# A graph layer's down projection: two tiles seeded and evicted by ScalarE in place of three added by VectorE

**Profiler page.** The page is one execution under the profiler, slowest core; times in us unless marked ns, Lnnn a source line. Parts: engine busy times, 40 slices in busy tenths (PEclk is TensorE's granted clock), DMA queues, the critical chain, the costliest instruction groups (busy, mean ns, idle before and its releaser), DMA issues.

```text
span 709.4 us, 11725 instructions
## 1 busy us (share of the span) xinstructions
PE 690.3 (97%) x3794; PEld 351.4 (50%) x3794; DVE 553.9 (78%) x1039; ACT 283.4 (40%) x478; POOL 349.1 (49%) x443
## 2 busy tenths in 40 slices
PE   5999999999999999999999999999999999999996
PEld 3454455544555544566654444444444444446752
DVE  7988888887666788886898765869877779766866
ACT  5355456774445466555333334521000000008541
POOL 3777767998666878775265440011111111114227
PEclk9999999999999999999999999999999999999999
DMA  9825423573000000000000006054322122100507
GB/s 344 267 61 119 88 56 88 179 238 120 0 0 0 1 1 1 1 0 1 1 1 0 1 1 237 1 179 74 109 68 65 53 72 62 35 12 1 105 1 289
DMA packets 51749, 52.02 MB, mean 73 GB/s; under 512 B 35459, under 2 KB 36491, under 8 KB 51697
## 3 DMA queue, kind: packets, MB, share of 16 engines
q1 hardware_dynamic: 51696, 51.35, 24.4%
HBM read 37.96 MB, written 5.12 MB: 61 GB/s over the span
## 4 chain that ended last, share of the span: by engine, by line
PE 74%; DVE 12%; issue 4%; POOL 3%; DMA 2%; ACT 1%; DVEq 1%; POOLq 1%; SPq 0%
PE bank L659 16%; PE bank L909 13%; PE bank L852 12%; PE bank L785 12%; PE bank L740 11%; PE bank L963 4%; DVE mem L1392 3%; DVE counts L1522 2%; PE bank L641 2%; DVE mem L1685 2%; PE bank L991 2%; POOL hot_src L514 2%; PE bank L844 1%; DMA mem<-in_x 1%; DMA mem<-in_L_mix_bo 1%
## 5 line engine op out<-in xcount | busy, mean ns | idle before, releaser
L659 PE MATMUL bank<-mem 128*128 128x512 f16 x960 | 222.1, 380 | 0.8 <-DMA mem<-mem 0.7
L514 POOL TENSOR_SCALAR hot_src<-iota_p,src_col 125x128 bf16<-125x128 bf16 x252 | 190.5, 770 | 14.5 <-issue 14.5
L659 PEld LDWEIGHTS bank<-mem 128*128 128x128 f16 (+1 forms) x960 | 90.0, 98 | 96.3 <-issue 2.7
L1522 DVE TENSOR_TENSOR counts<-bank,counts 128x120 f32 x328 | 92.3, 282 | 47.3 <-PE bank L641 7.6
L909 PE MATMUL bank<-mem 128*128 128x512 f16 (+1 forms) x504 | 105.5, 369 | 0.0
L740 PE MATMUL bank<-mem 128*128 128x512 f16 (+2 forms) x576 | 105.1, 340 | 0.0
L785 PE MATMUL bank<-mem 128*128 128x512 f16 x420 | 92.3, 380 | 0.0
L852 PE MATMUL bank<-mem 128*128 128x512 f16 x400 | 88.0, 380 | 0.3 <-DVE mem L1852 0.3
L909 PEld LDWEIGHTS bank<-mem 128*128 128x128 f16 x504 | 49.3, 98 | 53.7 <-issue 0.3
L740 PEld LDWEIGHTS bank<-mem 128*128 128x128 f16 (+1 forms) x576 | 55.3, 98 | 41.3
L598 POOL TENSOR_TENSOR cols<-cols 128x1 f32<-128x1 f32 x10 | 5.5, 554 | 138.9 <-DVE cols L1879 138.9
(11 more groups left out here) (196 smaller groups left out, 880.3 us busy)
## 6 DMA issues: line engine op xcount, KB each, us to landing
mem<-in_x SPq DMA_DIRECT2D x18, 512.0 KB, 3.9
out_x<-mem SPq DMA_DIRECT2D x9, 512.0 KB
mem<-in_L_mix_Wk SPq DMA_DIRECT2D x4, 1024.0 KB, 9.7
mem<-in_L_mix_Wv SPq DMA_DIRECT2D x4, 1024.0 KB, 8.3
mem<-in_L_mix_Wq SPq DMA_DIRECT2D x4, 1024.0 KB, 5.0
mem<-in_L_gnn_W SPq DMA_DIRECT2D x4, 1024.0 KB, 7.5
mem<-in_L_mix_Wo SPq DMA_DIRECT2D x4, 1024.0 KB, 6.3
mem<-in_L_ffn_w_down SPq DMA_DIRECT2D x4, 352.0 KB, 3.1
```

The costliest lines, as they stand in the source:

```text
L514: pool.tensor_scalar(hot_src[0:EC, i, c, :], iota_p[0:EC, :], src_col[0:EC, i, c:c + 1], None, ALU.is_equal).then_inc(S["hot_src_ready"], 1)
L659: last = pe.matmul(o[:, :], xT[:, a * K + k, bass.ds(t * P, P)], w16[i][:, k, b, :], start=(at == 0 and not seeded), stop=(at == len(parts ...
L1522: dve.tensor_tensor(window, agg[i][:, k * WC:(k + 1) * WC], window, ALU.add).then_inc(S["adj_added"], 1)
```

**Old kernel.**

| what | value |
|---|---|
| median of 3 runs (lowest, highest) | 712.16 us (711.29, 712.34) |
| the profiled execution's own time, and its span | 711.18 us, 709.4 us |
| busy over the span: PE, DVE, ACT, POOL | 690.3, 553.9, 283.4, 349.1 us |
| granted TensorE clock, mean | 0.998 of full speed |
| first matmul of the down stage (L991) | 686.75 us |
| GpSimd's seven additions (L615) | 689.16 to 704.63 us |
| VectorE's last eviction (L1983) ends | 705.24 us |

**Computes.**

```python
def reference(x, src, dst, ...):                  # x: 1250 x 1024, f32
    xn = _layernorm(x)
    x = x + gnn(xn, src, dst) + mix(xn)
    x = x + ffn(_layernorm(x))
    return x

def ffn(x, clip_x, clip_down, w_gate, w_up, w_down):   # hidden width 352
    xq = _act_fake_quant(x, clip_x[0])
    gate = jnp.einsum('bsh,ih->bsi', xq, _weight_fake_quant(w_gate))
    up = jnp.einsum('bsh,ih->bsi', xq, _weight_fake_quant(w_up))
    h = _act_fake_quant(jax.nn.silu(gate) * up, clip_down[0])
    return jnp.einsum('bsi,hi->bsh', h, _weight_fake_quant(w_down))
```

**Patch.** Two tiles, 5 and 9, use the split weights in place of 3, 6 and 9. For each of their halves ScalarE first writes x / `s_d` into the PSUM bank (the seed, by the new column `s_inv`), TensorE accumulates on it, and ScalarE evicts it with the scale `s_d`. The other eight tiles are evicted by VectorE with both scales. The additions of x are GpSimd's, except tile 3's, which VectorE does whole after tile 4's evictions, and columns 320 to 1,023 of tile 7, which it does after tile 8's. The last tile is stored in two halves. Two semaphores go: `m_prev` becomes part of `m_ready`, and `silu_table` is dropped.

```diff
-Y_SPLIT, Y_SHARED, Y_DVE = (3, 6, 9), 8, 704
-Y_ON_POOL = [t for t in range(T) if t not in Y_SPLIT]
+Y_SPLIT, Y_DVE_FROM = (5, 9), {3: 0, 7: 320}
+Y_SCALED = [t for t in range(T) if t not in Y_SPLIT]
+Y_ON_POOL = [t for t in Y_SCALED if Y_DVE_FROM.get(t) != 0]
+Y_ADD_AFTER = {4: 3, 8: 7}
...
+        def moved(t, n):
+
+            return 2 * Y_SCALED.index(t) + n + 1
...
             for t in range(T):
-                rows = LAST if t == T - 1 else P
+                if t == T - 1:
+                    for n in range(2):
+                        half = slice(n * HALF, (n + 1) * HALF)
+                        sp.wait_ge(SC["y_act"], 2 * Y_SPLIT.index(t) + n + 1)
+                        sp.dma_start(out[P * t:P * t + LAST, half], x2[0:LAST, t, half]).then_inc(SC["stored"], 16)
+                    continue
                 if t in Y_SPLIT:
-                    sp.wait_ge(SC["y_moved"], 2 * t + 2)
-                else:
-                    if t == Y_SHARED:
-                        sp.wait_ge(SC["y_dve"], 1)
+                    sp.wait_ge(SC["y_act"], 2 * Y_SPLIT.index(t) + 2)
+                if t in Y_DVE_FROM:
+                    sp.wait_ge(SC["y_dve"], list(Y_DVE_FROM).index(t) + 1)
+                if t in Y_ON_POOL:
                     sp.wait_ge(SC["y_pool"], Y_ON_POOL.index(t) + 1)
-                sp.dma_start(out[P * t:P * t + rows, :], x2[0:rows, t, :]).then_inc(SC["stored"], 16)
-            sp.wait_ge(SC["stored"], 16 * T)
+                sp.dma_start(out[P * t:P * (t + 1), :], x2[:, t, :]).then_inc(SC["stored"], 16)
+            sp.wait_ge(SC["stored"], 16 * (T + 1))
...
             for t in Y_ON_POOL:
-                pool.wait_ge(SC["y_moved"], 2 * t + 2)
+                pool.wait_ge(SC["y_moved"], moved(t, 1))
                 pool.wait_ge(S["consts"], 3)
-                s = slice(Y_DVE if t == Y_SHARED else 0, D)
+                s = slice(0, Y_DVE_FROM.get(t, D))
                 pool.tensor_tensor(x2[:, t, s], x2[:, t, s], y_t[t % 4][:, s], ALU.add).then_inc(SC["y_pool"], 1)
...
                 for n in range(2):
-                    if t >= 4:
-                        pe.wait_ge(SC["y_moved"], 2 * t + n - 7)
+                    if t in Y_SPLIT:
+                        pe.wait_ge(SC["y_seed"], 2 * Y_SPLIT.index(t) + n + 1)
+                    elif t >= 4:
+                        pe.wait_ge(SC["y_moved"], moved(t - 4, n))
...
+            def y_seeds(t):
+
+                act.wait_ge(SC["h_rs"], 2)
+                for n in range(2):
+                    if t - 4 in Y_SPLIT:
+                        act.wait_ge(SC["y_act"], 2 * Y_SPLIT.index(t - 4) + n + 1)
+                    else:
+                        act.wait_ge(SC["y_moved"], moved(t - 4, n))
+                    act.activation(y_bank[2 * (t % 4) + n][:, :], x2[:, t, n * HALF:(n + 1) * HALF], ACT.Copy,
+                                   scale=s_inv).then_inc(SC["y_seed"], 1)
+
+            def y_out(t):
+
+                for n in range(2):
+                    act.wait_ge(SC["y_full"], 2 * t + n + 1)
+                    act.activation(x2[:, t, n * HALF:(n + 1) * HALF], y_bank[2 * (t % 4) + n][:, :], ACT.Copy,
+                                   scale=s_d).then_inc(SC["y_act"], 1)
...
                 act.activation(hq[:, :, c0:c0 + w], h8[:, :, c0:c0 + w], ACT.Copy).then_inc(SC["hq"], 1)
+                if i == 2:
+                    y_seeds(Y_SPLIT[0])
+            y_out(Y_SPLIT[0])
+            y_seeds(Y_SPLIT[1])
+            y_out(Y_SPLIT[1])
...
+            dve.reciprocal(s_inv, s_d).then_inc(SC["h_rs"], 1)
             dve.wait_ge(SC["wd_lo"], FB)
-            for t in range(T):
-                if t not in Y_SPLIT and t - 4 in Y_ON_POOL:
+            for t in Y_SCALED:
+                if t - 4 in Y_ON_POOL:
                     dve.wait_ge(SC["y_pool"], Y_ON_POOL.index(t - 4) + 1)
+                if t - 4 in Y_DVE_FROM:
+                    dve.wait_ge(SC["y_dve"], list(Y_DVE_FROM).index(t - 4) + 1)
                 for n in range(2):
                     half = slice(n * HALF, (n + 1) * HALF)
                     dve.wait_ge(SC["y_full"], 2 * t + n + 1)
-                    if t in Y_SPLIT:
-                        dve.scalar_tensor_tensor(x2[:, t, half], y_bank[2 * (t % 4) + n][:, :], s_d, x2[:, t, half], ALU.mult,
-                                                 ALU.add).then_inc(SC["y_moved"], 1)
-                    else:
-                        dve.scalar_tensor_tensor(y_t[t % 4][:, half], y_bank[2 * (t % 4) + n][:, :], s_d, d_row[:, half],
-                                                 ALU.mult, ALU.mult).then_inc(SC["y_moved"], 1)
-                if t == Y_SHARED:
-                    dve.wait_ge(SC["y_moved"], 2 * t + 2)
-                    dve.tensor_tensor(x2[:, t, 0:Y_DVE], x2[:, t, 0:Y_DVE], y_t[t % 4][:, 0:Y_DVE], ALU.add).then_inc(SC["y_dve"], 1)
+                    dve.scalar_tensor_tensor(y_t[t % 4][:, half], y_bank[2 * (t % 4) + n][:, :], s_d, d_row[:, half],
+                                             ALU.mult, ALU.mult).then_inc(SC["y_moved"], 1)
+                if t in Y_ADD_AFTER:
+                    a = Y_ADD_AFTER[t]
+                    s = slice(Y_DVE_FROM[a], D)
+                    dve.wait_ge(SC["y_moved"], moved(a, 1))
+                    dve.tensor_tensor(x2[:, a, s], x2[:, a, s], y_t[a % 4][:, s], ALU.add).then_inc(SC["y_dve"], 1)
```

More of the change, by code:

```diff
@@ L201, in gps_layer @@
         ln_rstd, ln_shift, xn_scale, xn_shift = ln[:, 0:T], ln[:, T:2 * T], xn[:, 0:T], xn[:, T:2 * T]
-        mx, m_col, ones, s_d, rs_d, max_inv, x_scale = col(T), col(), col(), col(), col(), col(), col()
+        mx, m_col, ones, s_d, s_inv, rs_d, max_inv, x_scale = col(T), col(), col(), col(), col(), col(), col(), col()
         x_ends, x_dev, dev = col(6), col(6), col()
@@ L223, in gps_layer @@
         SF = sems("raw_in0", "raw_in1", "wq_ready", "w16_ready", "wT_in0", "wT_in1", "diag", "drow_full")
-        SC = sems("clip_in", "c_step", "m_prev", "m_ready", "m_all", "exp", "silu_table", "h_max", "h_rs", "h_8", "hq_first", "d_row", "gus", "xn_columns", "affine", "q_ready", "xln", "xlnT_full",
-                  "xlnT", "xq_first", "qT_in0", "qT_in1", "qT_in2", "qT_in3", "gate_full", "silu", "up_moved", "hq", "y_full", "y_moved", "y_dve", "y_pool", "wd_scaled", "wd_hi", "wd_lo", "stored")
+        SC = sems("clip_in", "c_step", "m_ready", "m_all", "exp", "h_max", "h_rs", "h_8", "hq_first", "d_row", "gus", "xn_columns", "affine", "q_ready", "xln", "xlnT_full",
+                  "xlnT", "xq_first", "qT_in0", "qT_in1", "qT_in2", "qT_in3", "gate_full", "silu", "up_moved", "hq", "y_full", "y_moved", "y_seed", "y_act", "y_dve", "y_pool", "wd_scaled", "wd_hi", "wd_lo", "stored")
         def over_tiles(tile):
@@ L914, in tile_b @@
                         pe.wait_ge(SC["d_row"], 2)
-                        pe.wait_ge(SC["m_prev"], 1)
+                        pe.wait_ge(SC["m_ready"], 1)
                         pe.matmul(bank[2][:, 0:P], ones_m, max_diag[:, 0, :], start=True, stop=True)
@@ L941, in _ @@
             keep_busy(3)
-            pe.wait_ge(SC["m_ready"], 1)
+            pe.wait_ge(SC["m_ready"], 2)
             pe.matmul(bank[2][:, P:P + LAST], ones_m[0:LAST, :], max_diag[0:LAST, 1, 0:LAST], start=True,
@@ L972, in _ @@
             keep_busy(6)
-            pe.wait_ge(SC["m_ready"], 2)
+            pe.wait_ge(SC["m_ready"], 3)
             pe.matmul(bank[2][:, 0:P], ones_m, max_diag[:, 0, :], start=True, stop=True).then_inc(SC["m_all"], 1)
@@ L991, in _ @@
                             last = pe.matmul(y_bank[2 * (t % 4) + n][:, :], hq[0:r, b, t * P:(t + 1) * P],
-                                             w[0:r, b, n * HALF:(n + 1) * HALF], start=(b == 0 and w is weights[0]),
-                                             stop=(b == FB - 1 and w is weights[-1]))
+                                             w[0:r, b, n * HALF:(n + 1) * HALF],
+                                             start=(b == 0 and t not in Y_SPLIT),
+                                             stop=(b == FB - 1 and w is weights[-1]), skip_group_check=t in Y_SPLIT)
                     last.then_inc(SC["y_full"], 1)
@@ L1300, in _ @@
                 act.activation(wd_half[0][0:n, b, :], wd_scaled[b][0:n, :], ACT.Copy).then_inc(SC["wd_hi"], 1)
-            act.activation(clip[:, 7:8], clip[:, 6:7], ACT.Silu).then_inc(SC["silu_table"], 1)
+            act.activation(clip[:, 3:4], clip[:, 6:7], ACT.Silu)
             def affine(t):
@@ L1897, in tile_b @@
                     step(dve.tensor_reduce(m_col, mx[:, 0:T - 1], AX.X, ALU.max))
-                    dve.tensor_scalar(max_diag[:, 0, :], ident[:, :], m_col, None, ALU.mult).then_inc(SC["m_prev"], 1)
+                    dve.tensor_scalar(max_diag[:, 0, :], ident[:, :], m_col, None, ALU.mult).then_inc(SC["m_ready"], 1)
             over_tiles(tile_b)
```

**Forecast.** The prediction took GpSimd's additions, then tile 8's store and tile 9's two behind it, to bound the end. GpSimd's 1.08 us and the extra issue moved it 1.1 to 1.4 us, giving 713.4 us, range 711.9 to 714.2.

**Effect.** About level: a run takes 0.12% more time than it did.

The changed kernel takes 712.34 us (median of 22 runs, 711.63 to 713.54); the kernel before, on the same chips, 711.63 us (22 runs, 710.86 to 712.67). The ratio is 1.0012 with a 95% interval of 1.0007 to 1.0018: slower by 0.5 to 1.3 us of 711.6.

The account below looks back on a forecast made before the run.

Parts of the forecast that it names:

- TensorE no longer sets the end: Last stage: with six matmuls (1.3 us) taken away, TensorE's remaining work could end near 703.9 us, before the other engines.
- VectorE waits for GpSimd's instruction, then runs while GpSimd waits: Additions of x: the two engines' additions collide and take turns, read from VectorE's earlier 704-column addition, which ran 0.74 us.
- GpSimd ends 1.08 us later: End of GpSimd's additions: VectorE's 1,024 columns for tile 3 shut GpSimd out 1.08 us more, moving its end to 705.7.
- the exclusion: Additions of x: GpSimd shut out while VectorE adds, scaled from 0.74 us for 704 columns to 1.08 us for 1,024.
- tile 9's stores are queued behind tile 8's: Final stores: tile 9's two, long ready from ScalarE, wait behind tile 8's, which goes out about 1.1 us later.
- one issue more: Final stores: tile 9 goes out in two stores, one issue more than before; allowed up to 0.3 us.
- The end moves by 1.1 to 1.4 us: End of the span: the total delay the prediction expected from GpSimd's later end and the stores behind it.
- the extra issue: Final stores: the additional store issue for tile 9's second half, allowed up to 0.3 us.
- VectorE itself ends near 703: Last stage: VectorE's work was to end near 703 us, against 705.24 us before.
- The way to the other side: Tile 3's addition falls into a gap or costs GpSimd nothing; GpSimd ends near 703.9, time about 711.1 us; no separate chance.

**Why the prediction was right in its mechanism, and too high.**

The main cause: VectorE's new addition of x for tile 3, 1,024 columns with both operands in SBUF, shut GpSimd out for 1.0 us, and GpSimd now ends the computing. GpSimd's addition next to it took 3.35 us where the others take 2.33 to 2.37 us. With this one VectorE instruction left out it took 2.35 us again, the stage from its first matmul to the end took 22.76 us instead of 23.64 us (22.65 us before the change), and the kernel took 711.62 us, as the kernel before (711.74 us in the 33 runs beside it). The delay reaches the end because tile 8's store waits for GpSimd and tile 9's 392 KB, though ready 2.3 us earlier, go out behind it: with tile 9's stores issued first GpSimd ended just as late, 18.80 us after the first matmul, but the stage took 22.68 us.

- "TensorE no longer sets the end": right. Its six matmuls fewer moved its end from 17.09 to 15.79 us after the stage's first matmul, and VectorE, without tile 9's evictions, ended at 15.79 instead of 18.49 us. Neither gain reached the end, since GpSimd had ended only 0.6 us before VectorE (17.88 us), with tile 8's store behind it, and its load of 6,464 columns was left as it was. VectorE's end had in fact been worth little: without the addition for tile 3 VectorE ended at 14.88 us and GpSimd at 17.90 us, as before, and the stage was no shorter than before.
- That VectorE waits for GpSimd's instruction, then runs while GpSimd waits: right. VectorE's addition for tile 3 was issued at 694.98 us, ended at 697.96 us, and had its turn when GpSimd's running instruction ended, at 696.88 us. The Trainium skill, page "SBUF — State Buffer", section "Who interferes with whom", states that the ports which the two engines share are an exclusive lock, that a VectorE instruction with two SBUF inputs contends with a GpSimd instruction that reads SBUF, and that the issue order decides which of them blocks. The traces agree: VectorE's addition, issued second, waited for 1.90 us, and GpSimd's next took 1.0 us longer. VectorE's evictions, which read a PSUM bank and one SBUF tensor, left GpSimd's additions at 2.35 to 2.37 us.
- That GpSimd ends 1.08 us later: a little too large. The price of the exclusion was scaled by columns from the 704-column addition. VectorE did run for 1.08 us after its wait, but GpSimd's instruction next to it was only 1.0 us longer; when all of another tile's addition was VectorE's too, that cost a second GpSimd instruction 1.0 us again. In all GpSimd ended 0.92 us later.
- That tile 9's stores are queued behind tile 8's: right that they go out last, and that the end therefore follows GpSimd. With tile 9's stores issued ahead, from tile 8's issue to the end took 3.85 instead of 4.81 us, and the kernel 711.44 us. But "one issue more", for which the prediction allowed up to 0.3 us, costs at most about 0.2 us: with one store for tile 9 that tail took 4.64 us, and from the kernel before to the changed one it grew by 0.12 us (4.69 to 4.81 us).
- "The end moves by 1.1 to 1.4 us": too large. In the traces the stage grew by 0.99 us (0.87 us until tile 8's store, 0.12 us behind it), in the medians by 0.71 us, with 0.5 to 1.3 us as the interval. The two terms that were too large are the exclusion (1.08 us, measured 0.92 us at GpSimd's end and 0.87 us at tile 8's store) and the extra issue (up to 0.3 us, measured 0.12 us). Where the 0.28 us between traces and medians come from stays open; it lies ahead of the stage or in which executions were profiled.
- 713.4 us was 1.06 us too high. Half of that, 0.53 us, is the base: the three runs that it was added to had a median of 712.16 us, and 22 runs have 711.63 us. The other half is the two terms.
- "VectorE itself ends near 703": right, at 703.25 us.
- The way to the other side, an addition that falls into a gap and costs GpSimd nothing, didn't come: GpSimd had no gap, its seven additions ran from 689.88 to 706.26 us one behind the other.

**What to carry to other kernels.**

Before work is taken off the engine that ends last, look at the engine that ends next: here it ended only 0.6 us earlier, its load stayed, and the help given to it (an addition moved to VectorE) came at its own cost of 1.0 us a tile, because the two engines took turns. When additions with both operands in SBUF, like the f32 ones here, run on VectorE beside GpSimd, count them on GpSimd's time too. At the end of a kernel, stores that are ready should not be queued behind the one that is late: another order was worth 0.96 us here, as much as the change lost. And the chain of waits names one path only: in the kernel before it ended with VectorE, but with VectorE's end 3.6 us earlier and GpSimd's as it was the stage was no shorter.

**What the runs showed of the hardware.**

VectorE, once it has waited for GpSimd's running instruction, goes ahead of GpSimd's next one, although GpSimd had its next operands ready. The prediction read that off one addition of the kernel before (702.14 us), and it held for each one in these runs that was issued in the middle of a GpSimd instruction (694.98 and 701.84 us in the changed kernel, 701.62 us with the whole of tile 7 on VectorE). The longest wait that such an addition cost VectorE was 1.9 us, for 1.08 us of work. Issued as GpSimd's instruction ended (701.44 us, without the addition for tile 3), 704 columns took 0.88 us with the wait in it, and GpSimd's 320 columns beside them 1.60 us.

The issue of the second half of tile 9's store took 0.76 us, the first half's 0.42 us and tile 8's 0.33 us. It was as long when issued earlier (0.78 us, ahead of tile 8's store), and delayed nothing there, since GpSimd's addition for tile 8 ended only after it, at 703.79 + 2.33 = 706.12 us. What makes the second half longer, no run shows.
